# Four maxima later on VectorE, three scatters inside the next gathers, transposes of maxima at the end

### What does this kernel compute?

```python
def _L0_gnn_ref(A, X, W, b):
    mask = A != 0
    scores = jnp.where(mask, -jnp.arange(N), -jnp.inf)
    vals, idx = jax.lax.top_k(scores, 25)               # the first 25 neighbours
    feats = jax.vmap(lambda x, i: x[i])(X, idx)
    feats = jnp.where((vals > -jnp.inf)[..., None], feats, -jnp.inf)
    agg = feats.max(axis=2)
    agg = jnp.where((mask.sum(-1) <= 25)[..., None], jnp.maximum(agg, 0.0), agg)
    return relu(concat([X, agg], -1) @ W + b)

h = relu(layernorm(x)); x = x + _L0_gnn_ref(adj, h, W0, b0)   # sampled maximum
h = relu(layernorm(x)); x = x + _L1_gnn_ref(h, adj, W1, a1)   # attention, softmax over axis 1
h = relu(layernorm(x)); x = x + _L2_gnn_ref(h, adj, W2, a2)   # attention, softmax over axis 2
h = relu(layernorm(x)); x = x + _L3_gnn_ref(h, ...)           # two graph convolutions with elu
```

### Which lines change?

On VectorE the maximum of tile 4 takes the place of that of tile 5, tile 5 that of tiles 6 and 7, tile 6 goes behind the selections ahead of the second `divide`, and tile 7 behind the last addition to X, after `x_final`. On GpSimd the scatters of tiles 5, 6 and 7 of graph g-1 are issued after the first five gathers of tile 0 of graph g, and after the end of the gathers for the last graph. On TensorE `turn_maxima` moves from the second convolution to just ahead of `maxima_part`. SyncE loads the maxima after all of `kraw`, and ScalarE copies them after all of `kinds`.

```diff
--- before.py
+++ after.py
@@ -24,6 +24,8 @@
 FIRST = (0, 25, 50, 68, 0, 12, 25, 34)
 FREED = (-2, 0, None, None, 1, None, 2, None)
 GROWS = 92
+
+DEFER = 5
 KINDS = SAMPLES + 1
 
 GROUPS = 256
@@ -323,11 +325,9 @@
             for t in range(5):
                 load_adj(3, t)
             load_x(1, 1)
-            for t in range(3, 6):
+            for t in range(3, T):
                 load_kinds(0, t)
             load_agg(0, first=True)
-            for t in range(6, T):
-                load_kinds(0, t)
 
             def iteration(g, q, left=4):
                 if left >= 1:
@@ -346,11 +346,9 @@
                     for t in range(5):
                         load_adj(g + 4, t)
                 if left >= 1:
-                    for t in range(3, 6):
+                    for t in range(3, T):
                         load_kinds(g + 1, t)
                     load_agg(g + 1)
-                    for t in range(6, T):
-                        load_kinds(g + 1, t)
                 sp.wait_ge(x_final, g + 2)
                 sp.sem_inc(sp_turn, 1)
                 sp.dma_start(out_v[g], xs[q][:, :, :]).then_inc(out_stored, 16)
@@ -414,6 +412,9 @@
                     pool.wait_ge(reduced, 8 * g + FREED[t])
                 pool.sem_inc(pool_turn, 1)
                 for s in range(slots):
+                    if t == 0 and s == DEFER and not first:
+                        for late in range(5, T):
+                            scatter_best(g - 1, 1 - q, late)
                     row = FIRST[t] + s
                     gather_slot(q, t, s, gath[:, row * C:(row + 1) * C]).then_inc(gathered[t], 16)
                 if slots == SAMPLES:
@@ -456,14 +457,15 @@
                     gather_tile(g, q, t, first)
                     if 3 <= t < T - 1:
                         scatter_best(g, q, t - 3)
-                for t in range(4, T):
-                    scatter_best(g, q, t)
+                scatter_best(g, q, 4)
 
             gather(0, 0, first=True)
             with pool.Fori(0, (B - 2) // 2) as pair:
                 gather(pair * 2 + 1, 1)
                 gather(pair * 2 + 2, 0)
             gather(B - 1, 1)
+            for t in range(5, T):
+                scatter_best(B - 1, 1, t)
 
         @block.scalar
         def _(act):
@@ -625,9 +627,9 @@
                         copy_kinds(g + 1, t)
                 elu(g, 2)
                 if left >= 1:
-                    move_aggT(g + 1)
                     for t in range(6, T):
                         copy_kinds(g + 1, t)
+                    move_aggT(g + 1)
 
             act.wait_ge(norm0_ready, 1)
             normalise0(0, 0)
@@ -647,11 +649,9 @@
             move_h0T(0)
             act.wait_ge(lists_ps, 3)
             act.sem_inc(act_turn, 1)
-            for t in range(6):
+            for t in range(T):
                 copy_kinds(0, t)
             move_aggT(0)
-            for t in range(6, T):
-                copy_kinds(0, t)
             with act.Fori(0, (B - 4) // 2) as pair:
                 for q in range(2):
                     iteration(pair * 2 + q, q)
@@ -1006,8 +1006,6 @@
                 V.tensor_scalar(flat(mask[:, :, :]), flat(kinds[:, :, :]), 1.0, None, ALU.is_equal).then_inc(mask_ready, 1)
                 if left >= 3:
                     classes(g + 3, o)
-                if left >= 1:
-                    reduce(g + 1, 4)
                 dve.wait_ge(prob_sb, 16 * g + 16)
                 link(V.reciprocal(rtotal[:, :], total[:, :]))
                 dve.wait_ge(ctx_done, 8 * g + T)
@@ -1023,13 +1021,12 @@
                 V.reciprocal(rdegree[:, :], degree[:, :]).then_inc(rdegree_ready, 1)
 
                 if left >= 1:
-                    reduce(g + 1, 5)
+                    reduce(g + 1, 4)
                 split(g, 0)
                 if left >= 3:
                     mark(placed_at)
                 if left >= 1:
-                    reduce(g + 1, 6)
-                    reduce(g + 1, 7)
+                    reduce(g + 1, 5)
                 if left >= 4:
                     select(g + 4, q, (0,), range(0, 7))
                 divide(g, 0)
@@ -1043,12 +1040,16 @@
                     list_nodes(g + 3, listed).then_inc(lists_taken, 1)
                 if left >= 4:
                     select(g + 4, q, (1, 2), range(5, PASSES))
+                if left >= 1:
+                    reduce(g + 1, 6)
                 divide(g, 1)
                 elu(g, 1)
                 for h in range(2):
                     dve.wait_ge(hc_ps, 4 * g + 2 + h + 1)
                     last = V.tensor_tensor(X[:, COLS[h]], psB[:, COLS[h]], X[:, COLS[h]], ALU.add)
                 last.then_inc(x_final, 1)
+                if left >= 1:
+                    reduce(g + 1, 7)
                 settle_links()
 
             dve.sem_inc(x_final, 1)
@@ -1185,7 +1186,6 @@
                     sort_lists(*lists)
                 if following:
                     nodes_again(g + 1)
-                    turn_maxima(g + 1)
                 for h in range(2):
                     pe.wait_ge(hc_ready, 4 * g + 2 * n + h + 1)
                     transpose_half(psB, hcT, h).then_inc(hc_ps, 1)
@@ -1318,6 +1318,7 @@
                     pe.wait_ge(lists_taken, g + 2)
                 conv(g, 1, following=left >= 1)
                 if left >= 1:
+                    turn_maxima(g + 1)
                     maxima_part(g + 1)
 
             pe.wait_ge(consts_ready, 4)
```

### What does the profiler show before the change?

One profiled execution on the slowest core, in us unless ns is written; L12 is line 12 of the kernel. 1 busy time (PEld: TensorE's weight loads), 2 busy tenths in 40 slices (PEclk: granted clock), 3 DMA queues, 4 the chain that ended last, 5 costly groups with the idle time before them and its releaser, 6 DMA issues.

```text
span 1689.2 us, 20506 instructions
## 1 busy us (share of the span) xinstructions
PE 1038.7 (61%) x6146; PEld 681.0 (40%) x6146; DVE 1252.8 (74%) x3516; ACT 682.1 (40%) x1119; POOL 1084.0 (64%) x1056
## 2 busy tenths in 40 slices
PE   0000101857786676957785788577886787668777
PEld 0000101436443553446343644264445543544373
DVE  6895686899869986899689977897458544844472
ACT  1000001534453534544453445354456354534443
POOL 0077777777677767777777767777777777760000
PEclk9999755877788787968887778878897899788889
DMA  5143335423362326431552345221622252112000
GB/s 188 37 139 73 95 103 170 138 51 84 118 187 63 88 52 224 87 91 43 167 155 50 85 133 170 63 60 45 199 52 64 51 187 51 49 45 87 1 1 13
DMA packets 95533, 158.85 MB, mean 94 GB/s; under 512 B 20326, under 2 KB 62316, under 8 KB 95340
## 3 DMA queue, kind: packets, MB, share of 16 engines
q0 software_dynamic: 33280, 68.22, 16.9%
q1 hardware_dynamic: 62060, 88.62, 15.9%
HBM read 144.18 MB, written 12.58 MB: 93 GB/s over the span
## 4 chain that ended last, share of the span: by engine, by line
POOL 39%; DVE 26%; issue 18%; PE 9%; ACT 4%; DMA 3%; SPq 1%; POOLq 1%; DVEq 0%; ACTq 0%
POOL gath L397 38%; DVE best L847 3%; DVE score L878 3%; DVE stats L699 2%; DMA gath<-h_rows,order 2%; DVE found L799 2%; PE psA L1169 2%; DVE top L797 2%; PE psA L1237 2%; DVE tmp L858 1%; ACT hn L539 1%; DVE kinds L826 1%; PE psB L1134 1%; DVE found L782 1%; DVE xs L1015 1%
## 5 line engine op out<-in xcount | busy, mean ns | idle before, releaser
L397 POOL DMA_INDIRECT gath<-h_rows,order x976 | 1012.8, 1038 | 379.5 <-issue 300.9
L847 DVE TENSOR_REDUCE best<-gath 128x128 f32<-128x3200 f32 (+3 forms) x64 | 223.1, 3492 | 89.1 <-DMA gath<-h_rows,order 84.9
L1134 PE MATMUL psB<-ident,hn 128*128 128x128 f32 x192 | 53.3, 434 | 232.5 <-ACT hn L539 209.7
L500 ACT ACTIVATE prob<-score,negmax 128x1024 f32<-128x1024 f32 x128 | 147.1, 1149 | 121.6 <-DVE negmax L878 70.1
L1169 PE MATMUL psA<-mask,score 128*128 128x512 bf16 x768 | 170.0, 381 | 0.0
L539 ACT ACTIVATE hn<-xs,shift,root 128x128 f32<-128x128 f32 x168 | 66.9, 481 | 217.3 <-DVE shift L712 217.3
L1281 PE MATMUL psB<-prob,gz 128*128 128x512 f32 x256 | 128.8, 633 | 18.6 <-ACT gz L510 18.6
L1237 PE MATMUL psA<-gn,probT 128*128 128x128 f32 x1024 | 135.4, 291 | 0.0
L1134 PEld LDWEIGHTS psB<-ident,hn 128*128 128x128 f32 x192 | 34.4, 217 | 246.4 <-ACT hn L539 222.1
L1237 PEld LDWEIGHTS psA<-gn,probT 128*128 128x128 f32 x1024 | 130.3, 207 | 0.6
L1213 PE MATMUL psC<-exactly,before_bf 128*128 128x208 bf16 x8 | 2.3, 286 | 195.0 <-DVE exactly L814 195.0
(11 more groups left out here) (167 smaller groups left out, 2321.2 us busy)
## 6 DMA issues: line engine op xcount, KB each, us to landing
raw<-in_adj_dram SPq DMA_DIRECT2D x64, 512.0 KB, 4.2
kraw<-in_adj_dram SPq DMA_DIRECT2D x64, 512.0 KB, 5.9
gath<-h_rows,order POOLq DMA_INDIRECT x976, 2.6
h<-in_x_dram SPq DMA_DIRECT2D x8, 512.0 KB, 8.2
h_rows<-h SPq DMA_DIRECT2D x8, 512.0 KB, 3.6
xs<-in_x_dram SPq DMA_DIRECT2D x8, 512.0 KB, 4.3
hn<-agg_rows SPq DMA_DIRECT2D x8, 512.0 KB, 7.4
out_dram<-xs SPq DMA_DIRECT2D x8, 512.0 KB, 3.5
```

The lines of the kernel that those rows point to most:

```text
L397: return nc.gpsimd.indirect_dma_start(out=dst, out_offset=None, in_=h0_rows[q][:, :], in_offset=bass.IndirectOffsetOnAxis(ap=order[q][:, t ...
L500: nc.scalar.activation(prob[:, t % 2, :], score[:, t % 2, :], ACT.Exp, bias=negmax[:, t:t + 1], scale=-1.0, accum_out=total[:, t:t + 1]).t ...
L847: V.tensor_reduce(out=best[:, t, :], in_=rows.rearrange("p (s c) -> p c s", c=C), axis=AX_X, op=ALU.max).then_inc(reduced, 1)
L1134: last = nc.tensor.transpose(dst[:, t * P:(t + 1) * P], src[:, t * P:(t + 1) * P], ident[:, :])
```

### What were the times without the change?

| | |
|---|---|
| time, median of 3 runs | 1693.34 us (1689.77 to 1693.8) |
| the profiled execution: time, span | 1691.04 us, 1689.2 us |
| TensorE busy, granted clock | 1038.7 us (61%), 0.835 |
| VectorE busy | 1252.8 us (74%) |
| ScalarE busy | 682.1 us (40%) |
| GpSimd busy | 1084.0 us (64%), 1056 instructions |
| chain of work that ended last | POOL 39%, DVE 26%, issue 18%, PE 9%, ACT 4%, DMA 3% |

### Did it help?

Change in run time: +10.8%.

| | before | after |
|---|---|---|
| time, median | 1693.02 us | 1875.78 us (1871.7 to 1877.75) |
| ratio, 95% interval | | 1.108 (1.106 to 1.110) |
| span of the profiled execution | 1689.2 us | 1869.9 us |
| GpSimd, waits for maxima ahead of gathers and scatters | 34.0 us | 243.4 us |
| VectorE, wait for gathers ahead of its maxima | 84.9 us | 199.5 us |

The kernel is 10.8% slower. From the page after, the busy shares and the chain: every engine does the work of before in a longer span, and TensorE, which was 9% of the chain, is now 23% of it.

The account below looks back on a forecast made before the run. GpSimd's serial gathers together with VectorE were taken to bound the kernel's middle. 1693 us plus 120, 40 and 17, less 2, gave 1868, lowered to 1862 for quicker gathers; range 1825 to 1895, 8 times in 10.

Parts of the forecast that it names:

- The loop: Between GpSimd and VectorE: gathers wait for tile 7's maximum, now after the last addition; period 211 us, 30 more.
- tile 7's maximum to that of tile 2: GpSimd's scatters and remaining gathers between graphs: tile 2 comes some 91 us after that maximum.
- tile 2's maximum to the last addition's end: VectorE's own chain within an iteration: 122 us before, taken as 118 after maxima of other tiles move.
- tile 7's own maximum: On VectorE, behind the last addition to X: adds 2 us to the period.
- four full periods, added: The four full iterations, each with the longer period: +120 us.
- two periods without selections, added: The two iterations without selections go from 168 us each to near 188: +40 us.
- ahead of the last graph, more than before: Scatters, load, transposes, copies and product behind tile 7's maximum, not hidden by gathers there: +17 us.
- first graph: The first graph of the kernel gains 2 us.
- The gain that was counted and did not come: On VectorE, tile 4's maximum leaves the chain (2.85) and tile 5's replaces two (4.00): 4 us of removed work.
- gathers that might run quicker beside less work: On GpSimd, gathers no longer sharing their time with the convolutions may be a little quicker; 1868 us summed, 1862 predicted.
- The rival: GpSimd's slack absorbs the pause of about 35 us; VectorE saves 4 us in seven iterations: 1665 us; chance 0.02 faster, 0.02 within 0.3%.

### Why was the prediction right?

**The cause.** The kernel is slower because GpSimd issues in program order: among the next graph's first gathers it now has three scatters that wait for maxima of the graph before, and the change takes these maxima later, that of tile 7 only behind the last addition of VectorE's iteration. In the period looked at, GpSimd stands 17.0 us at the scatter of tile 6 and 14.2 us at that of tile 7. VectorE in turn waits 8 to 11 us for the gathers of tile 0 and 15 to 17 us for those of tile 2. With the four maxima alone put back, everything else as changed, the kernel took 1685.7 us against 1875.8 us. With the scatters behind 24 gathers instead of 5 and nothing else altered, it took 1759.5 us: 116 us of the loss go with the gathers that had stood behind the scatters, though GpSimd still stands 7.6 us at the last one. The 66 us that this run still took over the 1693.0 us of before lie in the way of the maxima by scatter, load, transposes, copies and product, which now starts after the last addition; it shows as a wait of 11 to 12 us ahead of each iteration. When tile 7's maximum was also put ahead of the second divide, 47 of the 66 went (1712.5 us). Seven of the waits are about 80 us, more than the 66; against them stands that VectorE waited 44.1 us for gathers in the run with 24 gathers, and 84.9 us before. The PSUM page of the Trainium skill (PSUM — Partial Sum Buffer, "Engine vs sequencer instructions") says that the queues of ScalarE, VectorE and GpSimd are strictly first in, first out; the trace agrees, with 17.01 and 14.19 us in which gathers that needed nothing stood behind two waiting scatters.

**The loop.** The prediction took the period as the way from tile 7's maximum to tile 2 of the next graph plus VectorE's way back, 211 us instead of 180.6. The trace has 211.7 (687.20 to 898.85). Its two long parts were each about 3 us off, in opposite directions, so that the period came out within 1 us is in part luck:

| | predicted | measured |
|---|---|---|
| tile 7's maximum to that of tile 2 | 91 | 778.82 - 690.53 = 88.3 |
| tile 2's maximum to the last addition's end | 118 | 900.37 - 778.82 = 121.6 |
| tile 7's own maximum | 2 | 1.9 |
| four full periods, added | 120 | 845.4 - 726.0 = 119.4 |
| two periods without selections, added | 40 | 384.1 - 335.8 = 48.3 |
| ahead of the last graph, more than before | 17 | 13.0 |
| first graph | -2 | -0.2 |

The scatters of tiles 5 and 6 are out before tile 7's maximum, so one scatter follows it and not three (2.6 us less). The prediction counted on tile 7's maximum alone. GpSimd also waits 6.3 us for that of tile 5, ahead of its first gather, since the buffer of rows is not free before; here it costs nothing, because the wait for tile 6's maximum comes after it.

**The gain that was counted and did not come.** The prediction took 4 us a period off VectorE's way from tile 2's maximum to the last addition, for the moved maxima. Of it 1.8 came in the period looked at: that way is 123.4 us before (899.82 to 1023.20; the prediction had reckoned 122) and 121.6 after. Over the four full periods it is 122.3 before and 121.6 after on average, so less than 1 us came. The largest part of the 4 was the 2.85 us of tile 4's maximum ahead of the second attention's result. In its place VectorE now waits 2.02 us for the last product of TensorE, which that maximum had hidden:

```profile
838.94 0.28 DVE L814 TENSOR_TENSOR exactly<-atleast 128x208 bf16<-128x208 bf16 x1
839.13 0.19 DVE L1010 RECIPROCAL rtotal<-total 128x8 f32<-128x8 f32 x1
841.34 2.16 DVE L1013 SCALAR_TENSOR_TENSOR xs<-psA,rtotal,xs 128x128 f32<-128x128 f32 x8 [2.02 <-PE psA L1237]
```

**The size.** The terms summed to 1868 us, and 6 us were taken off for gathers that might run quicker beside less work. That allowance did not come where it counts: from the last scatter to tile 2's maximum the 63 gathers took 1.37 us each (86.5 us), as the 68 did before (93.5 us). The two shorter periods were under-sized by 8 us: 188 us leave 95 for VectorE's way from tile 2 to the last addition, beside the 91 and 2; that way took 104.6 and 102.6 us, against 106.3 and 105.9 before. The 17 us for the last graph were 4 too many. Together these sizes put the forecast of 1862 below the measured 1875.8, inside the range.

**The rival.** For the time not to be slower, the pause had to fall into slack of GpSimd. It did not: VectorE's wait for gathers rose from 84.9 to 199.5 us. What kept the estimate simple is that VectorE had already waited 2 us for tile 2, so that every later gather moved the period. The clock of TensorE is no rival: the four runs of after had mean granted clocks from 0.816 to 0.840, and the one with the lowest clock was the fastest.

**The parts of the change on their own.** The change on GpSimd is not bad by itself. With VectorE's maxima where they were, five gathers ahead of the scatters fill the time in which GpSimd had waited for the last two maxima, and the kernel took 0.6% less than before (ratio 0.994, interval 0.9924 to 0.9957), although the later transposes cost about 1.6 us an iteration. With the scatters put back and the maxima late, the kernel took 1918.0 us, 42 more. What decides is where tile 7's maximum stands: ahead of the second divide, where it ended 12.9 us before the end of the last addition instead of 1.8 us after it, the kernel took 1778.2 us. With that and the scatters behind 24 gathers it took 1712.5 us, where 1690 had been expected. There the wait for tile 5's maximum, 8.8 us ahead of the first gather, does cost: the 24 gathers start that much later, the scatters go 5 to 8 us after tile 7's maximum, and VectorE waits 5.8 us for the product. Whether putting back tile 5's maximum alone would win this rest was not tried.

### What carries over to other kernels?

When an engine that issues in order feeds a loop with another, find the instruction that each waits for and add the way around: a consumer moved back by x costs about x per round once there is no slack (14.7 us of place, 13.6 us of period, for a maximum of 1.9 us). Work may be deferred on the producer only as far as it comes when its input is ready: too early it stops everything behind it (5 gathers: 1876 us), too late it delays those who need it (24 gathers, with an early maximum: 1712.5 us). Look at every wait of that engine ahead of the deferred work, too: one that is hidden behind a longer wait (6.3 us for tile 5's maximum) comes out when the longer one is gone. An instruction taken off a chain gives back its length only if the next input is already there.

### What did the runs show of the hardware?

While VectorE writes a mask of 128 x 8192 bf16 in 2.3 us, a GpSimd gather beside it takes 2.6 us instead of 0.94, here in the kernel before. Of its 24 masks 21 fall among gathers, and each has one such beside it, of 2.4 to 3.1 us:

```profile
847.75 0.94 POOL L397 DMA_INDIRECT gath<-h_rows,order  x1 [0.30 <-issue]
848.50 2.32 DVE L970 TENSOR_SCALAR mask<-kinds 128x8192 bf16<-128x8192 bf16 x1
849.00 2.62 POOL L397 DMA_INDIRECT gath<-h_rows,order  x1 [0.30 <-issue]
851.93 0.94 POOL L397 DMA_INDIRECT gath<-h_rows,order  x1 [0.30 <-issue]
```

The Trainium skill (DMA: Bandwidth & Descriptors, "SWDGE vs HWDGE vs iDMA") says that GpSimd writes the descriptors of its DMAs into SBUF state that VectorE locks it out of in its two-port mode; these rows are in line with it, with 1.7 us lost beside a mask. No row tells in which mode the mask was written and no run took it away, so the cause is argued here and not shown. The load of 512 KB of maxima took 4.5 us to landing after and 7.4 before, by the two pages.
